# Combine weights and their selection matrix on 128 partitions instead of 32

## The diff under test

`sel`, `comb_2` and `comb_t` get 128 rows (columns, for `comb_2`) instead of 32. GpSimd fills the new columns of both `comb_2` and the whole of `sel` with zeros in its first stage, and ScalarE's copy into `sel` waits for that. The transpose, the copy `take_comb` and the spread, whose own line is unchanged, take all 128 partitions.

```diff
-        sel = sb("sel", [2 * E, PAIRS * P], f32r)
+        sel = sb("sel", [P, PAIRS * P], f32r)
...
-        comb_2 = each("comb_2", B, [P, R, 2 * E], f32r)
-        comb_t = each("comb_t", B, [2 * E, N], f32r)
+        comb_2 = each("comb_2", B, [P, R, P], f32r)
+        comb_t = each("comb_t", B, [P, N], f32r)
...
-                    m = nc.tensor.transpose(bank_turn[b][0][0:2 * E, tile(r)], comb_2[b][:, r, :].bitcast(fp32), ident[:, :])
+                    m = nc.tensor.transpose(bank_turn[b][0][:, tile(r)], comb_2[b][:, r, :].bitcast(fp32), ident[:, :])
...
             def take_sel():
                 act.wait_ge(sems["ld_sel"], 16)
-                activate(sel[:, :], sel_raw[:, :], Copy).then_inc(sems["sel_done"], 1)
+                act.wait_ge(sems["pads_ready"], 1)
+                activate(sel[0:2 * E, :], sel_raw[:, :], Copy).then_inc(sems["sel_done"], 1)
...
-                activate(comb_t[b][:, :], bank_turn[b][0][0:2 * E, 0:N], Copy).then_inc(sems["ct_sb"], 1)
+                activate(comb_t[b][:, :], bank_turn[b][0][:, 0:N], Copy).then_inc(sems["ct_sb"], 1)
...
                 pool.wait_ge(sems["small_ready"], 1)
+                for b in range(B):
+                    nc.gpsimd.memset(comb_2[b][:, :, 2 * E:].bitcast(fp32), 0.0)
+                nc.gpsimd.memset(sel[:, :].bitcast(fp32), 0.0).then_inc(sems["pads_ready"], 1)
...
-                tt(comb_2[b][:, :, E:], comb[b][:, :, :], comb_2[b][:, :, 0:E].bitcast(fp32),
+                tt(comb_2[b][:, :, E:2 * E], comb[b][:, :, :], comb_2[b][:, :, 0:E].bitcast(fp32),
```

More of the change, by code:

```diff
@@ L284, in build @@
         ONCE = ("wqk_ps", "wv_ps", "wqk_sb", "wv_sum_done", "wv_done", "rows_mean", "rows_done",
-                "gate_hi", "gate_lo", "up_hi", "up_lo", "sel_done", "zero_ready", "small_ready", "sqrt_loaded",
+                "gate_hi", "gate_lo", "up_hi", "up_lo", "sel_done", "zero_ready", "small_ready", "pads_ready", "sqrt_loaded",
                 "silu_loaded", "outer_pool", "outer_dve", "sum_dve", "sum_pe", "root_done", "newton",
```

## The computation

```python
x = x + layernorm(attn(layernorm(x)))        # 16 heads of 8, rotated q and k, decay, group norm, WO
flat = layernorm(x)
logits = flat @ router_w.T
topk_scores, topk_idx = top_k(logits + router_bias, 2)
combine[token, topk_idx] = softmax(topk_scores)          # 16 weights for each token, two not zero
hidden = silu(flat @ gate[e]) * (flat @ up[e])           # for each expert e
out = sum_e combine[:, e] * (hidden_e @ down[e])
out = out + (silu(flat @ sh_gate.T) * (flat @ sh_up.T)) @ sh_down.T
x = x + layernorm(out)
```

## Baseline

| What | Value |
|---|---|
| time, median of three executions | 72.48 us (71.95 to 72.86) |
| profiled execution, slowest core (core 1): time from its first to its last instruction | 71.7 us |
| spans of the 8 cores | 69.1 to 71.7 us |
| TensorE matmuls, busy | 57.5 us (80%) |
| VectorE, busy | 42.1 us (59%) |
| ScalarE, busy | 39.2 us (55%) |
| GpSimd, busy | 36.9 us (52%) |
| share of TensorE in the chain that ended last | 52% |

### Profiler output for the unedited kernel

One profiled execution on the slowest core, in us unless ns is written; L12 is line 12 of the kernel. 1 busy time (PEld: TensorE's weight loads), 2 busy tenths in 40 slices (PEclk: granted clock), 3 DMA queues, 4 the chain that ended last, 5 costly groups with the idle time before them and its releaser, 6 DMA issues.

```text
span 71.7 us, 1192 instructions; the slowest of 8 cores (69.1 to 71.7 us)
## 1 busy us (share of the span) xinstructions
PE 57.5 (80%) x332; PEld 45.5 (63%) x332; DVE 42.1 (59%) x122; ACT 39.2 (55%) x131; POOL 36.9 (52%) x59
## 2 busy tenths in 40 slices
PE   0150699968999609999599999999999999999900
PEld 0110688514782305899499988878888877879900
DVE  0040289979999999689989658651800223134350
ACT  5220003769951784465778888642836637838540
POOL 3040004699999936975101459565196465766100
PEclk9999999999999995599999999999999999999999
DMA  0867999950000000000000000000000000000012
GB/s 1 222 82 223 258 321 317 308 162 21 0 0 0 0 0 5 0 5 9 0 0 0 0 0 0 0 0 0 9 5 0 0 0 0 0 0 9 21 53 73
DMA packets 2214, 3.77 MB, mean 53 GB/s; under 512 B 512, under 2 KB 1536, under 8 KB 2208
## 3 DMA queue, kind: packets, MB, share of 16 engines
q1 hardware_dynamic: 2208, 3.70, 18.0%
HBM read 3.43 MB, written 0.26 MB: 52 GB/s over the span
## 4 chain that ended last, share of the span: by engine, by line
PE 52%; DVE 23%; DMA 8%; issue 6%; ACT 4%; POOL 2%; SPq 2%; DVEq 0%; ACTq 0%; POOLq 0%
DMA wv_in<-in_wv 8%; PE bank_a L565 7%; PE bank_c L552 7%; PE bank_s L565 6%; PE bank_u L497 3%; DVE qs L793 3%; PE bank_u L498 3%; PE bank_u L499 3%; DVE ret_f L821 3%; DVE ret L800 3%; ACT y_sq L666 3%; PE bank_g L497 2%; PE bank_s L457 2%; PE bank_y L497 2%; DVE qk L773 2%
## 5 line engine op out<-in xcount | busy, mean ns | idle before, releaser
L699 ACT ACTIVATE cbc<-bank_c 128x256 f32<-128x256 f32 x16 | 6.2, 385 | 7.8 <-PE bank_c L552 7.4
L944 DVE TENSOR_TENSOR hid<-bank_u,part 128x256 f32<-128x256 f32 x8 | 3.4, 425 | 11.2 <-POOL part L1064 7.6
L723 POOL TENSOR_TENSOR kv<-qk,v 128x512 f32<-128x512 f32 x6 | 6.7, 1142 | 6.2 <-ACT v L601 6.2
L457 PE MATMUL bank_s<-kv,mask 128*128 128x512 f32 x16 | 9.1, 680 | 0.9 <-POOL kv L723 0.9
L1064 POOL TENSOR_TENSOR part<-sil,cbc 128x256 f32<-128x256 f32 x8 | 5.8, 729 | 4.8 <-ACT cbc L699 4.8
L565 PE MATMUL bank_a<-d_centred,hid 128*128 128x128 f32 x36 | 6.9, 291 | 0.0
L1064 POOL TENSOR_TENSOR hid<-part,cbc 128x256 f32<-128x256 f32 x8 | 5.8, 732 | 2.1 <-ACT cbc L699 2.1
L552 PE MATMUL bank_c<-comb_t,sel 32*128 32x256 f32 x16 | 6.1, 379 | 0.0
L497 PE MATMUL bank_u<-xm_hi,w_up 128*128 128x256 f32 x18 | 5.9, 328 | 0.0
L457 PEld LDWEIGHTS bank_s<-kv,mask 128*128 128x128 f32 x16 | 2.8, 214 | 4.6 <-POOL kv L723 2.4
L565 PE MATMUL bank_s<-d_centred,hid 128*128 128x128 f32 x36 | 5.7, 286 | 0.0
(11 more groups left out here) (171 smaller groups left out, 161.4 us busy)
## 6 DMA issues: line engine op xcount, KB each, us to landing
d_in<-in_downs SPq DMA_DIRECT2D x1, 640.0 KB, 8.4
g_in<-in_gates SPq DMA_DIRECT2D x1, 584.0 KB, 10.3
u_in<-in_ups SPq DMA_DIRECT2D x1, 576.0 KB, 11.7
rot<-in_rotation SPq DMA_DIRECT2D x1, 512.0 KB, 6.3
x<-in_x SPq DMA_DIRECT2D x2, 128.0 KB, 2.8
x<-in_x SPq DMA_DIRECT2D x1, 256.0 KB, 6.6
result<-x SPq DMA_DIRECT2D x2, 128.0 KB, 1.7
w_in<-in_qk SPq DMA_DIRECT2D x1, 192.0 KB, 2.6
```

Source lines behind the costliest of these rows:

```text
L457: m = mm(bank_state[h][:, :], before, kv[b][r][h][:, :], start=(r == 0), stop=(r == R - 1))
L699: activate(cbc[j][:, :], bank_c[:, 0:N], Copy).then_inc(sems["cbc_done"], 1)
L723: return engine.tensor_tensor(kv[b][r][h][:, :].rearrange("p (h u v) -> p h u v", u=DH, v=DH), k.unsqueeze(3).broadcast_to([P, HH, DH, DH] ...
L944: tt(dst[:, :], bank_up[(b * UNITS + n) % 2][:, 0:N], other[:, :], ALU.mult).then_inc(up_used(b, n)[0], 1)
```

## On the chip

Faster: a run takes 8.1% less time than it did.

| | before | after |
|---|---|---|
| time, median | 72.44 us (71.95 to 72.86) | 66.88 us (66.14 to 66.97) |
| ratio, 95% interval | | 0.919 (0.912 to 0.926) |
| profiled execution: slowest core | span 71.7 us | span 65.2 us (its time 66.96 us) |
| TensorE matmuls busy | 57.5 us | 51.1 us |
| GpSimd busy | 36.9 us | 38.2 us |

A forecast was written before the change was run, and what follows sets the result against it. TensorE's own order of work was taken as the bound from first spread to last down product: 72.48 us, less 6.2 us for sixteen spreads and followers, plus 0.9 us for new waits, gives 67.2 us, range 66.0 to 69.3 us.

The forecast's parts named there:

- one term too large: New waits of TensorE on GpSimd, ScalarE and the second sequence's normalisation and routing: 0.9 us taken off the gain, an estimate.
- a way to no gain: At the spreads: the extra comes from something every spread keeps, ScalarE's copy or its bank; time stays at 72.5 us.
- The lesser form: At the products behind the spreads: only the follower's share goes, which gives about 69.3 us.
- The sum on the chain: From first spread to last down product: 0.19 us per spread plus 0.20 us per follower, 16 times, 6.2 us back.
- a spread every 1.30 us: Spread spacing before, 0.91 us after; leaves GpSimd's 0.73 us product behind each spread little room.
- The additions: GpSimd zeroes pads in 3.4 us of idle time at the start; copies keep their columns on more partitions; small cost.
- the 73 us: At the kernel's start: the time in the no-gain case if the memsets hold up the first layer norm.

## Review

### Why the prediction was right, and one term too large

**The cause.** The kernel got faster, 72.44 to 66.88 us, because TensorE no longer switches between products that contract over 128 rows and products that contract over 32. Each of the sixteen spread products of the kernel before stood alone among products of 128 rows, so each made two switches, one in front and one behind. A switch in front made the spread hold the chain for 0.31 us instead of 0.12. The switch behind made its follower late by 0.20 us: ten times that is a group of down products (a pair holds the chain for 0.42 us instead of 0.22), and six times a gate or up product (0.32 instead of 0.12). With all else of the change kept and only the product back on 32 rows, the kernel took 72.69 us, which is the time before.

**The rivals.** The prediction named a way to no gain: that the surcharge belongs to something that every spread keeps, its wait for ScalarE's copy or its one bank. The changed kernel keeps both, and its spreads hold the chain for 0.12 us. The lesser form, that only the follower's share goes and the time is 69.3 us, did not come either: both shares went.

**It is a switch and not a slow product.** Done twice in a row on 32 rows, the spread showed 0.31 us for the first, 0.12 for the second, and then 0.42 for the pair behind them. On every core that kept its clock, the sixteen second products made TensorE's stretch of expert work, from the first spread to the last down product, 1.91 us longer, 0.12 us each. So a product of 32 rows is as fast as one of 128 when the one ahead of it has 32 rows too. The Trainium skill has both halves: "TensorE: Matmul & The Clock Gate", in the section "Why this matters for your kernels", says that a single product over 32 rows takes the time of one over 128, and this trace agrees for the second of such a pair (0.12 and 0.12 us). For one that stands alone among products of 128 rows the measurement differs, 0.31 us on the chain. "TensorEngine Tiling (Array Packing)", section "Key Properties", says "Changing tiling mode (not just tile) drains the TensorE", and the traces agree as far as they show it, if a product over 32 or 64 rows counts as another mode than one over 128, which is my reading: before, the weight load behind a spread's own load started 0.31 us after it, while in the changed kernel, where all heights are equal, loads start every 0.12 us. That the array empties at a switch is the page's statement; the trace shows the late loads.

**Rows of zeros cost nothing here, and 64 rows are no better than 32.** With the spread on 64 rows the kernel took 72.55 us, again the time before, with the same 0.31 and 0.42 us. Three quarters of the rows that the changed product contracts over are zeros. It holds the chain for the same 0.12 us as an up product without such rows, so it is cheaper than leaving them out.

**The sum on the chain held.** The prediction took TensorE to work without a gap from the first spread to the last down product, and the trace agrees: every piece of the chain in that stretch is TensorE's. It counted 0.19 us for each spread and 0.20 us for its follower, sixteen times, which is 6.2 us. TensorE's stretch from the first spread to the last down product shrank from 25.30 to 19.52 us, by 5.78 us, and on every core of the two profiled executions it is the same to 0.02 us. Compared piece by piece, the spreads gave 2.87 us of it and the followers 3.14, and all other pieces together became 0.24 us longer. One spread, behind the routing products of 16 columns, still holds the chain for 0.22 us, in the changed kernel as in one where each spread is done twice on 128 rows, so it gave back 0.10 less. No copy holds it up: the one that it needs was done at 46.95 us, and it starts at 47.17.

**The term that was too large.** For new waits of TensorE on the other engines the prediction took off 0.9 us. The trace has 0.23 us of them. The transposes of the second sequence's normalised input hold the chain for 0.39 us instead of 0.22, since VectorE ends the second half of that input only at 44.88 us. The spread behind the eight down products takes 0.18 instead of 0.12, since ScalarE's copy ahead of it ends at 46.08 us and the spread starts at 46.13. Both waits are gone where each spread is done twice on 128 rows, which gives the other engines more time: there the transposes are back at 0.22 us and the spread at 0.12. The sum then closes: the other ninety pieces of the stretch changed by at most 0.02 us each and grew by 0.07 us in all.

Why the waits are so small is in part argued. The prediction reckoned with a spread every 1.30 us, and 0.91 after the change, but that is the shortest distance and holds only in places: the spreads start 1.49 us apart on average before and 1.13 us after, and 0.92 us at the closest. And where they are closest, GpSimd, whose 0.73 us product follows each of them, kept up: its idle time in front of its eight products of the second sequence fell from 4.8 to 1.1 us, and was still there.

The forecast was 67.2 us for 66.88. Against the stretch its two errors partly cancel: it took off 0.7 us too much for waits, and counted 0.2 us too much as given back (0.10 at the spread behind the products of 16 columns, the rest in hundredths at the followers and the other pieces). Of the 5.8 us of the stretch the median time shows 5.6. The missing 0.2 us is not explained; it is less than the 0.8 us by which the four executions of the changed kernel differ.

**The additions were free, as said.** The memsets, two of 192 columns and one of 1024, end at 2.55 us, 2.4 us before GpSimd has its next work (1.8 us at the least on the other cores), so the 73 us that the prediction gave for memsets in the way of the first layer norm did not come. The two copies of the transposed weights take 0.38 us on 128 partitions where they took 0.36 and 0.37 on 32. The matrix's copy takes 1.04 us in both kernels; it did not get more partitions, as the prediction had it, but stayed on 32.

**The gain adds up by switches.** With the first sequence's eight spreads on 32 rows and the second's on 128, the kernel took 69.68 us, between 72.6 and 66.9. So the gain does not sit in one part of the kernel; 5.6 / 16 = 0.35 us belongs to each spread.

### What to carry to other kernels

Where TensorE is the bound and a short product stands alone among products of full height, look at two numbers in the chain: what the short product holds, and what the one behind it holds, each against its like elsewhere. If both are high, pad the rows with zeros once, outside the loop, or put the short products next to each other so that one switch in and one out serve them all. The second way was shown only for the same product done twice in a row, not for different ones. Padding halfway (64 rows) brought nothing here.

### What the runs showed of the hardware that was not expected

- **Thirty-two output columns made no switch.** The transposes of the combine weights in the kernel before read 128 rows and gave 32 columns. Two of them hold the chain for 0.22 us, and their follower for its plain 0.12, so 32 columns caused no surcharge there. A plain product of 32 columns was not run. The chain of the kernel before:

```profile
54.07 0.22 PE bank_s L515 x2
54.29 0.12 PE bank_u L497
```

- **At half the clock the switch costs more, though not twice as much.** On the core whose granted clock fell to 0.50 in the kernel with the spread twice on 32 rows, the chain has 0.51 us for the first of the pair against 0.21 for the second, and 0.51 against 0.21 for the gate products behind them. So a switch costs 0.30 us at 1.2 GHz, against 0.19 to 0.20 at 2.4 GHz, while a plain product goes from 0.12 to 0.21.

```profile
58.13 0.51 PE bank_c L552
58.63 0.21 PE bank_c L553
58.85 0.51 PE bank_y L497
59.36 0.21 PE bank_y L498
```

- **The granted clock fell often with doubled short products.** In four of five executions of the kernel that does each spread twice on 32 rows, one to four cores had a lower mean granted clock, down to 0.80, and the time went up to 88.7 us. With each spread once that was so in one of ten on 32 rows, none of ten on 64, and one of nineteen of the kernel before that were timed beside these. TensorE had not been idle: the windows of the core with 85.0 us show it busy throughout while the clock goes from 1.00 to 0.50.

```profile
46.00:48.00 2.00, 2.00 (x16) 1.75 (x17) 0.46 (x2) 0.69 (x2) 0.82 (x2) 1.00 0.04 12
48.00:52.00 4.00, 4.00 (x19) 3.40 (x19) 1.79 (x12) 1.60 (x6) 2.34 (x7) 0.61 0.00 0
52.00:60.00 8.00, 8.00 (x33) 7.10 (x33) 0.00 (x0) 2.26 (x7) 2.08 (x3) 0.50 0.00 0
```

  The columns are the window, the sum, then PE, PEld, DVE, ACT and POOL busy with instructions, the granted clock, the DMA share and GB/s. The one execution with the spread twice on 128 rows kept 0.96 to 1.00 on all cores. Why the clock fell stays open; no run here was made to find out.
